# Graph network on one core: a reordered second layer, a ring of four for its scores, and value pieces of two tiles in the attention blocks

**Trace summary.** How to read it: one execution, slowest core, us unless ns; L and a number is a source line. 1 busy time by engine, 2 the same in 40 slices (tenths; PEclk the granted TensorE clock), 3 DMA queues, 4 the chain that set the end, 5 groups by cost and what they waited for, 6 DMA issues and landing times.

```text
span 2828.6 us, 39531 instructions
## 1 busy us (share of the span) xinstructions
PE 2661.3 (94%) x15785; PEld 1674.6 (59%) x15785; DVE 1600.2 (57%) x2621; ACT 1109.1 (39%) x1484; POOL 116.1 (4%) x96
## 2 busy tenths in 40 slices
PE   8989999998878769999999999999999999999999
PEld 5779544457766534566654566654566654566654
DVE  8673777728878634454543554543554543454543
ACT  2233554427776641354421344411344411344411
POOL 0000000010000000100010100010100010100010
PEclk9989999999989989999999999999999999999999
DMA  5254111200110401375710475711565800565802
GB/s 171 63 160 125 45 60 60 76 19 19 52 37 19 134 1 37 99 161 135 191 30 32 112 156 136 189 23 32 134 150 134 190 9 31 140 145 136 190 5 73
DMA packets 179836, 262.42 MB, mean 93 GB/s; under 512 B 26331, under 2 KB 128986, under 8 KB 177232
## 3 DMA queue, kind: packets, MB, share of 16 engines
q1 hardware_dynamic: 178845, 258.86, 35.9%
q10 hardware_dynamic: 816, 1.12, 0.1%
HBM read 225.49 MB, written 34.44 MB: 92 GB/s over the span
## 4 chain that ended last, share of the span: by engine, by line
PE 90%; ACT 4%; DVE 4%; issue 2%; DMA 0%; DVEq 0%; SPq 0%
PE psA L1748 12%; PE psC L1764 7%; PE psB L1794 6%; PE psB L1764 5%; PE psB L1782 5%; PE psD L1721 5%; PE psC L1721 4%; PE psB L1574 3%; PE psB L1527 3%; PE psA L1527 3%; PE psC L1861 2%; PE psD L1861 2%; PE psC L1527 2%; PE psD L1527 2%; PE psB L1379 2%
## 5 line engine op out<-in xcount | busy, mean ns | idle before, releaser
L851 ACT ACTIVATE MP<-MP,cols 125x1250 f32<-125x1250 f32 x160 | 214.1, 1338 | 424.3 <-DVE cols L1265 424.3
L1764 PE MATMUL psC<-MP 32*128 32x320 f32 (+1 forms) x1280 | 368.9, 437 | 6.6 <-DVE MP L1277 6.6
L1764 PE MATMUL psD<-MP 32*128 32x320 f32 (+1 forms) x1280 | 368.9, 437 | 0.0
L1764 PE MATMUL psB<-MP 32*128 32x290 f32 (+3 forms) x2560 | 368.9, 426 | 0.0
L1764 PEld LDWEIGHTS psB<-MP 32*128 32x128 f32 (+1 forms) x2560 | 290.9, 185 | 11.7 <-issue 0.2
L1277 DVE STREAM_TRANSPOSE MP<-MP 128x1280 f32<-128x1280 f32 x160 | 241.4, 1509 | 60.6 <-PE psB L1764 60.6
L1265 DVE CUSTOM_DVE_ANT_0 MP<-psA,OT 125x1250 f32<-125x1250 f32 x107 | 156.2, 1460 | 195.6 <-PE psA L1748 191.9
L1764 PEld LDWEIGHTS psC<-MP 32*128 32x128 f32 (+1 forms) x1280 | 232.5, 186 | 52.9 <-issue 21.3
L856 ACT ACTIVATE MP<-MP,cols 125x1250 f32<-125x1250 f32 x160 | 214.0, 1338 | 89.6 <-DVE cols L1270 89.6
L1764 PEld LDWEIGHTS psD<-MP 32*128 32x128 f32 (+1 forms) x1280 | 232.5, 186 | 0.0
L1794 PE MATMUL psB<-XT,WS 128*128 128x512 f32 (+1 forms) x576 | 216.3, 518 | 4.0 <-ACT MP L846 4.0
(11 more groups left out here) (311 smaller groups left out, 4509.2 us busy)
## 6 DMA issues: line engine op xcount, KB each, us to landing
OT<-mask_dram SPq DMA_DIRECT2D x107, 546.9 KB
MP<-value_dram SPq DMA_DIRECT2D x128, 256.0 KB, 7.0
MP<-mask_dram SPq DMA_DIRECT2D x53, 546.9 KB
MP<-in_spline_w SPq DMA_DIRECT2D x18, 1024.0 KB, 4.9
value_dram<-VH SPq DMA_DIRECT2D x32, 256.0 KB, 4.9
MP<-value_dram SPq DMA_DIRECT2D x64, 128.0 KB, 4.8
WS<-in_m_w SPq DMA_DIRECT2D x8, 1024.0 KB, 10.0
OT<-mask_dram SPq DMA_DIRECT2D x107, 63.5 KB
```

The costliest lines, as they stand in the source:

```text
L851: act.activation(p, p, ACT.Exp, bias=own(shift2, i), scale=-1.0, accum_out=own(den2, i)).then_inc(exped, 1)
L1764: mm = pe.matmul(strip_ps[a_][:, 0:T * w], values4[32 * a_:32 * a_ + rows, block, :], p[32 * a_:32 * a_ + rows, :, c, 32 * k:32 * k + w], ...
```

**Old kernel.**

| what | value |
|---|---|
| time, median of 3 (lowest, highest) | 2830.53 us (2828.25, 2832.0) |
| profiled execution, its own time | 2830.44 us |
| its span | 2828.6 us |
| TensorE busy | 2661.3 us (94%) |
| VectorE busy | 1600.2 us (57%) |
| ScalarE busy | 1109.1 us (39%) |
| second layer's transposes, first and last start | 635.7 and 973.6 us |
| ScalarE idle before a pair's first copy, steady part | 2.31 us |
| granted TensorE clock, 684 to 760 us; 800 to 974; 974 to 1030 | 1.00; 0.98; 0.82 |
| granted TensorE clock, 1070 to 1420 us | 1.00 |

**Task.**

```python
# second layer: 8 heads of 64
h = (x @ W_gat).reshape(N, 8, 64)
e = leaky_relu(a_src[src] + a_dst[dst], 0.2)
ex = exp(e - segment_max(e, dst)[dst])
alpha = ex / segment_sum(ex, dst)[dst]
out = segment_sum(alpha[:, :, None] * h[src], dst).reshape(N, 512) + gat_bias
out = (out - out.mean(0)) * rsqrt(out.var(0) + eps) * gamma + beta
x = layernorm(x + gelu(out) + x @ W_skip + b_skip)
# third layer
h = x @ W.T + b
x = layernorm(x + relu(segment_sum(norm[:, None] * h[row], col)))
# fourth: 4 blocks of 4 heads of 128
for i in range(4):
    y = cond_layer_norm(x, cond, ...)
    q, k, v = y @ wq + bq, y @ wk + bk, y @ wv + bv
    attn = softmax over the edges of each src of (q[src] * 128**-0.5 . k[dst])
    x = x + segment_sum(attn * v[dst], src) @ wo + bo
    y = cond_layer_norm(x, cond, ...)
    x = x + relu(y @ m_w1 + m_b1) @ m_w2 + m_b2
```

**Change tried.** In the second layer: `prepare1` is split into `raw1`, three tiles ahead, and `shift1`, two tiles ahead, over a ring of four slots; the transposed copies go from four buffers to three; TensorE's filler moves from behind `multiply1` (even tiles) to behind the transpose of odd tiles, and those who take its results move with it. At the seam: three memsets of VectorE go behind the batch-norm constants; TensorE's projection of the third layer goes ahead of the transpose of the normalised tile; ScalarE's degree goes ahead of its copy of that tile. In the blocks: the values of a head are projected, stored and loaded in four pieces (4, 2, 2, 2 tiles) in place of three (4, 4, 2), and each of the ten slots of a head has one piece.

```diff
-VALUE_TILES = ((0, 1, 2, 3), (4, 5, 6, 7), (8, 9))
+VALUE_TILES = ((0, 1, 2, 3), (4, 5), (6, 7), (8, 9))
+NV = len(VALUE_TILES)
+PIECES = ("v0", "v1", "q0", "q1", "q2", "k0", "k1", "k2", "v2", "v3")
+LAST_PIECES = ("v0", "v1", "v2", "v3")
...
-        pt1 = [PT[:, 2500 + N * i:2500 + N * (i + 1)].rearrange("p (j c) -> p j c", j=T) for i in range(4)]
+        pt1 = [PT[:, 2500 + N * i:2500 + N * (i + 1)].rearrange("p (j c) -> p j c", j=T) for i in range(3)]
+        slots1 = [PT[0:TP, 2500 + N * i:2500 + N * (i + 1)] for i in range(3, 3 + R1)]
...
# SyncE, one block
-                        if t == 1 and h:
-                            values_load(n - 1, 2)
-                        if 1 <= t <= 3:
-                            value_store(n, t - 1)
-                        if t == 5:
-                            values_load(n, 0)
-                        if t == 9:
-                            values_load(n, 1)
+                        if t <= 1 and h:
+                            values_load(n - 1, 2 + t)
+                            if t == 0:
+                                value_store(n - 1, 3)
+                        what, p = piece_of(h, t - 1) if t else (None, 0)
+                        if what == "v":
+                            value_store(n, p)
+                        if t in (5, 7):
+                            values_load(n, (t - 5) // 2)
+                        if t == 9 and h == HEADS - 1:
+                            values_load(n, 2)
...
# ScalarE, second layer
                 place1(i)
+                if i % 2 == 0 and i >= 4:
+                    take_fill(i // 2 - 2)
                 if i % 2 == 0 and i >= 2:
                     take_inv(i // 2 - 1)
-                if i % 2 and i >= 3:
-                    take_fill(i // 2 - 1)
...
# ScalarE, seam
+                if t < T:
+                    degree(t)
                 if 1 <= t <= T:
                     act.wait_ge(xt_turned, T + t)
                     act.activation(XT[:, :, TP * (t - 1):TP * t], bank_B[(t - 1) % 2].rearrange("p (c n) -> p c n", c=FC)[:, :, 0:TP], ACT.Copy).then_inc(xt_placed, 1)
-                if t < T:
-                    degree(t)
...
# VectorE, second layer
-            def prepare1(i):
+            def raw1(i):
...
-                if i >= R:
-                    dve.wait_ge(turned, G1 + i - R + 1)
-                dve.scalar_tensor_tensor(slot(i), ...
+                if i >= R1:
+                    dve.wait_ge(turned, G1 + i - R1 + 1)
+                dve.scalar_tensor_tensor(slots1[i % R1], ...
+            def shift1(i):
+
                 dve.wait_ge(raw_ready, G1 + i + 1)
                 settle(dve)
-                dve.tensor_tensor_reduce(slot(i), slot(i), M[0:TP, t, :], -1.0, NO_ROW, ALU.add, ALU.min, own(shift2, i)).then_inc(shifted, 1)
+                dve.tensor_tensor_reduce(slots1[i % R1], slots1[i % R1], M[0:TP, i % T, :], -1.0, NO_ROW, ALU.add, ALU.min, own(shift2, i, R1)).then_inc(shifted, 1)
...
-                what, k = fill_of(q)
+                what, k = fill_of(q - 1)
...
-                if i + 2 < N1:
-                    prepare1(i + 2)
+                if i + 3 < N1:
+                    raw1(i + 3)
+                if i + 2 < N1:
+                    shift1(i + 2)
                 if i % 2 and i >= 3:
                     take1(i // 2 - 1)
             take1(N1 // 2 - 1)
 
-            dve.wait_ge(acc_taken, A1 + N1 // 2)
-            for i in range(2):
-                dve.memset(strip_p[i][96:128, :], 0.0)
-            dve.memset(vh[96:128, T - 1, :], 0.0).then_inc(pads_cleared, 1)
...
             loops(0)
+            dve.wait_ge(acc_taken, A1 + N1 // 2)
+            for i in range(2):
+                dve.memset(strip_p[i][96:128, :], 0.0)
+            dve.memset(vh[96:128, T - 1, :], 0.0).then_inc(pads_cleared, 1)
...
# TensorE
                 turn1(i)
                 if i % 2 == 0 and i >= 2:
                     multiply1(i // 2 - 1)
+                if i % 2 and i >= 3:
                     fill(i // 2 - 1)
...
                 if t < T:
                     turn_back(t)
+                if t >= 2:
+                    project_h2(t - 2)
                 if 1 <= t <= T:
                     turn_x2(t - 1)
-                if t >= 2:
-                    project_h2(t - 2)
```

More of the change, by code:

```diff
@@ L46 @@
 R = 3
+R1 = 4
 NP = 1280
@@ L108, in program @@
         ident = sb("ident_sb", [128, 128])
-        cols = sb("cols", [128, 152])
+        cols = sb("cols", [128, 155])
         tiny = sb("tiny", [128, 1])
@@ L131, in program @@
         centre = column(8)
-        shift2, den2, inv2 = column(R), column(R), column(R)
+        shift2, den2, inv2 = column(R1), column(R1), column(R1)
         stats = sb("stats", [128, 12, 6])
@@ L324, in fill_of, with own @@
             return None, 0
-        def own(v, i):
-            return v[0:TP, i % R:i % R + 1]
+        def own(v, i, ring=R):
+            return v[0:TP, i % ring:i % ring + 1]
         def freed(i, per):
@@ L343, in piece_of @@
         def piece_of(h, t):
[L345 to L349, removed]
+            pieces = PIECES if h + 1 < HEADS else LAST_PIECES
+            return (pieces[t][0], int(pieces[t][1])) if t < len(pieces) else (None, 0)
         def mask_loaded(i):
@@ L505, in value_store @@
             def value_store(n, p):
-                sp.wait_ge(v_done, 3 * n + p + 1)
+                sp.wait_ge(v_done, NV * n + p + 1)
                 if n:
-                    sp.wait_ge(values_in, 64 * (3 * n + p - 2))
+                    sp.wait_ge(values_in, 64 * (NV * (n - 1) + p + 1))
                 tiles = VALUE_TILES[p]
@@ L513, in values_load @@
             def values_load(n, p):
-                sp.wait_ge(value_out, 16 * (3 * n + 3))
-                at_least(sp, values_in, 64 * (3 * n + p))
+                stored = NV if n % HEADS == HEADS - 1 else max(2, p + 1)
+                sp.wait_ge(value_out, 16 * (NV * n + stored))
+                at_least(sp, values_in, 64 * (NV * n + p))
                 if n:
-                    sp.wait_ge(chunk_used, T * (n - 1) + (4, 8, T)[p])
+                    sp.wait_ge(chunk_used, T * (n - 1) + VALUE_TILES[p][-1] + 1)
                 k0, k1 = 4 * VALUE_TILES[p][0], 4 * (VALUE_TILES[p][-1] + 1)
@@ L534, in _ @@
                     sp.wait_ge(bias3_added, proj_at(b, 0))
-                    sp.wait_ge(v_done, b * 3 * HEADS)
+                    sp.wait_ge(v_done, b * NV * HEADS)
                 sp.dma_start(bias3[0:TP, :], a["bo"][b].partition_broadcast(TP)).then_inc(bias3_in, 16)
@@ L560, in _ @@
                             weight(1, "m_w1", b)
-                        if h == HEADS - 1 and t == 3:
-                            sp.wait_ge(v_ready, 3 * (n + 1))
+                        if h == HEADS - 1 and t == 4:
+                            sp.wait_ge(v_ready, NV * (n + 1))
                             weight(2, "m_w2", b)
-                values_load(b * HEADS + HEADS - 1, 2)
+                values_load(b * HEADS + HEADS - 1, 3)
                 if b + 1 < BLOCKS:
@@ L753, in exponent1 @@
                 act.wait_ge(shifted, G1 + i + 1)
-                act.activation(slot(i), slot(i), ACT.Exp, bias=own(shift2, i), scale=-1.0, accum_out=own(den2, i)).then_inc(exped, 1)
+                act.activation(slots1[i % R1], slots1[i % R1], ACT.Exp, bias=own(shift2, i, R1), scale=-1.0, accum_out=own(den2, i, R1)).then_inc(exped, 1)
             def eye(i):
@@ L760, in eye @@
                 act.wait_ge(inv_step, I1 + i + 1)
-                act.activation(scaled_eye[0:TP, i % 4, :], ident[0:TP, 0:TP], ACT.Relu, scale=own(inv2, i)).then_inc(eye1, 1)
+                act.activation(scaled_eye[0:TP, i % 4, :], ident[0:TP, 0:TP], ACT.Relu, scale=own(inv2, i, R1)).then_inc(eye1, 1)
             def place1(i):
                 act.wait_ge(turned, G1 + i + 1)
-                act.activation(pt1[i % 4][0:TP, :, :], blocks_B[0:TP, :, 0:TP], ACT.Copy).then_inc(placed, 1)
+                act.activation(pt1[i % 3][0:TP, :, :], blocks_B[0:TP, :, 0:TP], ACT.Copy).then_inc(placed, 1)
             def take_inv(q):
@@ L1109, in prepare1 @@
                     dve.wait_ge(arow_in[h % 2], 64 * ((h + 1) // 2))
-                if i >= R:
-                    dve.wait_ge(turned, G1 + i - R + 1)
-                dve.scalar_tensor_tensor(slot(i), row_pair[h % 2][0:TP, 0, :], a_dst[0:TP, t, h:h + 1], row_pair[h % 2][0:TP, 1, :],
+                if i >= R1:
+                    dve.wait_ge(turned, G1 + i - R1 + 1)
+                dve.scalar_tensor_tensor(slots1[i % R1], row_pair[h % 2][0:TP, 0, :], a_dst[0:TP, t, h:h + 1], row_pair[h % 2][0:TP, 1, :],
                                          ALU.add, ALU.max).then_inc(raw_ready, 1)
+            def shift1(i):
                 dve.wait_ge(raw_ready, G1 + i + 1)
                 settle(dve)
-                dve.tensor_tensor_reduce(slot(i), slot(i), M[0:TP, t, :], -1.0, NO_ROW, ALU.add, ALU.min, own(shift2, i)).then_inc(shifted, 1)
```

(50 more changed lines are left out.)

**Effect.** New time over old: 0.976, so faster.

| | before | after |
|---|---|---|
| time, median (lowest, highest) of 4 runs each | 2829.59 us (2828.25, 2832.0) | 2761.66 us (2760.73, 2763.27) |
| span of the profiled execution | 2828.6 us | 2758.9 us |
| TensorE busy | 2661.3 us (94%) | 2656.2 us (96%) |

The ratio is 0.976, with a 95% interval of 0.9743 to 0.9777: 67.9 us less.

What follows compares the result with a forecast made beforehand. Second-layer pairs were taken as bound by TensorE's wait for ScalarE's copy, then by nearly full VectorE; TensorE nearly always busy in the blocks. 43 + 13 + 2 + 5 = 63 us off 2830.5 gives 2768 us, range 2755 to 2786.

Steps and rivals of the forecast that it cites:

- That the filler would cover the copies: Second layer: filler matmuls (about 1.8 us) and aggregation (2.3 us) between transposes cover each 1.2 us ScalarE copy.
- The pair at 7.0 to 7.1 us: Second layer: a pair of tiles falls from 8.27 us to 7.0 to 7.1, saving 40 x 1.2 = 48 us, 43 net.
- 8.27 - 1.39 = 6.9 us: Second layer: TensorE's time per pair once its 1.39 us wait for ScalarE's copy is covered.
- 6.8 us for the new order of raw scores and shift: Second layer: VectorE's 7.13 us of work per pair loses two 0.19 us gaps, leaving 6.8 us.
- the skip projection, 0.69 us in every second pair: Second half of the second layer: VectorE has 0.7 us more in every second pair for the skip addition.
- The condition steps, some 5 us lost: Second layer: the two condition steps stand closer to the aggregation that waits for them, costing some 5 us.
- The seam behind the layer: After the second layer: projection ahead of the normalised-tile wait saves 13 us; two memsets off the Gelu's path save 2 us.
- The blocks, 5 us from value pieces that fill every slot: Attention blocks: a piece in every slot covers most of TensorE's 11.9 us waits for the shift; 5 us saved.
- The way to a slower kernel: VectorE's queueing in the ring of four keeps the pair at 8.3 us; total 2835 us with smaller-piece waits; slower 0.03.
- its other half: Attention blocks: smaller value pieces make TensorE wait for VectorE 1.5 us in each of 16 heads, losing later gains.

**Why the prediction was right, and where its terms were off.**

The forecast was 2768 us (2755 to 2786), 63 us less; 2761.66 was measured, 67.9 us less. Its sum was 43 us in the second layer, 15 behind it and 5 in the blocks. That the total came within 5 us owes something to luck: the second layer gave 53.3 us, 10 more than forecast, and the 5 us of the blocks did not show.

**The main cause.** TensorE transposed two tiles back to back into one set of PSUM blocks, so in each of 40 pairs the second waited for ScalarE's copy of the first, 1.39 us in a steady pair and 56.6 us in all. With matmuls that don't need the blocks between nearly all transposes, the wait is 7.4 us in all, a steady pair takes 6.63 us in place of 8.27, and the stretch from the layer's first to its last transpose takes 284.6 us in place of 337.9: 53.3 of the 69.7 us by which the two profiled spans differ. With the filler moved alone the kernel took 2796.1 us beside 2828.2, with the ring of four and the earlier raw scores alone 2833.2, and with both 2780.9. So the order of TensorE is the main cause, 36.0 us of that stretch by itself, and the ring edit gives its 17.1 us only behind it.

**That the filler would cover the copies: right.** It was argued from the filler's 1.8 us and the aggregation's 2.3 us against a copy of 1.2 us, and in a steady pair both copies run under these matmuls. Four of the six waits that are left, 5.6 of 7.4 us, stand where there is no filler: two at the start of the layer and two behind the condition network's steps.

**The pair at 7.0 to 7.1 us, so 48 us gross and 43 net: too long.** The stretch became 53.3 us shorter. The step that was mis-sized is the pair's length, on both engines. On TensorE, 8.27 - 1.39 = 6.9 us counts only the idle time, and the pair fell by 1.64 us. In the kernel before, 2.65 us lay between the starts of the first and the second transposed tile, 1.39 of them idle, and 1.26 us between the second and the next matmul; now it is 1.18 and 1.19 us to the next matmul. That is 1.54 us less: the idle 1.39, 0.08 at the first tile and 0.07 at the second. The rest, 0.10 us, is in the filler. The 0.08 us fit a tile that was paid to its end when the next one waited for it, and now is followed at once: the aggregation starts 1.18 us after the start of the transposes and ScalarE's copy of them 1.29 us after it. What the 0.07 and 0.10 us are is not shown. The Trainium skill, "TensorE: Matmul & The Clock Gate", section "Step-by-step: what each phase is for", says that the drain of one matmul overlaps the fill of the next; these 1.18 and 1.29 us fit that.

On VectorE the forecast took 6.8 us for the new order of raw scores and shift, and it keeps up with 6.63, of which it is busy 6.50. In the order of before, where the shift directly follows the raw scores that it reads, it needed 7.03 us: so with the filler alone VectorE was the limit (301.9 us for the stretch), and the ring with the earlier raw scores took 17.1 us more off. Whether the fourth slot or the new place of the shift does this was not run; the shift's place gives VectorE 0.27 us twice in a pair, which would be enough for the 0.40 us between 7.03 and 6.63. VectorE was the next limit, as the forecast said, but behind the new order it no longer holds TensorE back in the steady pairs of the first half. In the second half VectorE also adds the skip projection, 0.69 us in every second pair as the forecast had it; there pairs of 6.61 and 6.83 us take turns, and two pairs at batch-norm statistics of 1.58 us take 7.5 and 7.8 us.

**The condition steps, some 5 us lost: right in kind, and the loss is larger.** The aggregation waited 2.7 and 1.3 us for ScalarE's activations of the condition network before, and 6.5 and 4.0 us after, 6.5 us more, since the filler that feeds them now stands one transpose ahead of the aggregation that waits, in place of two. And the two pairs behind these steps have no filler and wait 1.39 us as before. The five pairs around the steps took 816.20 - 767.20 = 49.0 us before and 796.26 - 747.39 = 48.9 us after, so the 5 x 1.64 = 8.2 us that other pairs gained are lost here.

**The seam behind the layer, 13 us from the projection ahead of the wait for the normalised tile and 2 from memsets out of the Gelu's way: right, a little small.** With this part alone the kernel took 2812.6 us beside 2828.2, and the stretch between the last transpose and the first scores 184.6 us in place of 204.2. A tile of the third layer's projection takes 4.81 us in place of 6.64; the wait that stays is 0.24 us in the steady part and 3.4 us over ten tiles, beside the 0.4 us each that were forecast. The change moves three memsets, where the forecast counted two; the Gelu's wait of 2.40 us is gone, and TensorE's wait for its result fell from 9.5 to 7.2 us with the seam alone.

**The blocks, 5 us from value pieces that fill every slot: not borne out.** With this part alone the kernel took 2830.6 us beside 2828.4 (ratio 1.0005, 0.9995 to 1.0015). The step that failed is that a shorter wait before the scores is a shorter stage. The waits did fall, from 11.9 to 7.7 us, but the value matmuls came in 16 more groups and were busy 155.9 in place of 151.9 us. That this is what took the gain back fits these numbers; that it comes from the ends of the added groups was not isolated.

**The way to a slower kernel** that was named, VectorE's queueing behind the ring of four keeping the pair at 8.3 us, did not come: with the ring of four and the filler moved the steady pair takes 6.63 us. Nor did its other half, more waits of TensorE for VectorE in the heads: with the value pieces alone the waits before the scores fell.

**What stays open.** The parts measured alone give 47.3 + 15.6 - 2.3 = 60.6 us of time, the whole 67.9. By stretches of the profiles they nearly add up: 53.1 us in the second layer, 19.6 at the seam and 1.3 in the blocks, 74.0 in all, beside 53.3 + 18.2 + 4.2 = 75.7 for the whole. The stretch ahead of the second layer, in which no instruction differs, took 635.7 to 645.8 us in the seven profiles, which is more than the gap of 7.3 us, but that the gap comes from there is not shown. Open too is which half of the ring edit brings its 17.1 us, the fourth slot or the shift one step behind its raw scores.

**What to carry to other kernels.**

Where one buffer goes from engine to engine and back, look at what the first engine does between two uses of it: work that doesn't need the buffer belongs there, and moving it costs no instruction. Count the engine that comes next before the order is changed, and mend it with the same change: the ring edit showed no gain alone and 17.1 us behind the new order. Look also for the turns of the loop that lack the filler: five pairs around the condition network gained nothing here. A gap of idle time in this steady loop gave back somewhat more than its length, 1.64 us for 1.39, while a wait that was filled by cutting work into more groups gave back nothing that shows in the time.

**What the runs showed of the hardware.**

**A wait on the own last instruction costs VectorE 0.27 us.** In both orders a raw-scores instruction stands directly ahead of a shift. Where the shift waits for just that one, their starts lay 732.74 - 731.05 = 1.69 us apart, with 0.19 us idle between; where it waits for the raw scores of the tile before, which are long done, 693.37 - 691.95 = 1.42 us, and the shift started before the end that the trace gives for the instruction ahead (693.45). The Trainium skill, "VectorE: DVE Perf Modes", section "The DRAIN you can't avoid", says of eight tensor_copy instructions that a semaphore after each took no longer than one behind the last. For this pair of instructions, with a wait on the one directly ahead, the measured difference is 0.27 us, and it decides here.

**The same matmuls at the two levels of the clock.** The aggregation's 40 matmuls took 2.32 us in the pair from 690.61 us, where the granted clock is 1.00, and 4.41 us behind the longest wait for the condition network, where it is 0.51 (785 to 790 us):

```profile
785.25 4.41 PE L1610 MATMUL psC<-MP,WS 125*64 125x125 f32 x40
```

**TensorE's granted clock differed between two profiles in code that no edit touches.** Windows of before and of after, from 600 us to the first transpose of the second layer; the number before the DMA share is the granted clock:

```profile
600.00:635.70 35.70, 29.82 (x176) 23.50 (x175) 12.53 (x25) 12.42 (x25) 13.49 (x10) 0.89 0.15 38
```

```profile
600.00:641.70 41.70, 35.99 (x178) 27.51 (x177) 14.61 (x29) 12.50 (x26) 12.26 (x10) 0.80 0.13 32
```

The share is a mean over the two levels, 1.2 and 2.4 GHz. The kernel after reaches the second layer 6.0 us later in this profile: 1.3 us of that are there when the same matmul starts at 591.9 and at 593.2 us, and 4.7 us come after it. An estimate from the two windows, 41.7 x 0.20 - 35.7 x 0.11 = 4.4 us, is what the lower clock would cost if all work in them went at its pace; whether it caused the delay or came with it is not shown. A difference of a few us between two profiles should be sought in such stretches before it is put down to a change.
